# Attention products on 64-row halves of the array instead of 96 and 98 rows

**Trace summary.** One profiled execution on the slowest core, in us unless ns is written; L12 is line 12 of the kernel. 1 busy time (PEld: TensorE's weight loads), 2 busy tenths in 40 slices (PEclk: granted clock), 3 DMA queues, 4 the chain that ended last, 5 costly groups with the idle time before them and its releaser, 6 DMA issues.

```text
span 538.3 us, 7046 instructions
## 1 busy us (share of the span) xinstructions
PE 429.9 (80%) x2033; PEld 255.1 (47%) x2033; DVE 334.3 (62%) x776; ACT 275.4 (51%) x510; POOL 97.7 (18%) x220
## 2 busy tenths in 40 slices
PE   2848989997788999978779999699889987454843
PEld 0524635343435666635336566365355653142743
DVE  5368668575576877755378778656767741524643
ACT  3400557453458657562475657465736767142522
POOL 6980010000025210021051300110521012101000
PEclk9755889998998999979788999879889997856876
DMA  7697500560870044252800055147200000200001
GB/s 248 170 146 88 81 2 1 81 82 1 144 114 2 1 62 67 35 80 68 152 1 0 2 79 80 26 55 120 58 2 4 0 2 0 97 0 2 1 0 40
DMA packets 22329, 29.54 MB, mean 55 GB/s; under 512 B 3404, under 2 KB 12436, under 8 KB 22296
## 3 DMA queue, kind: packets, MB, share of 16 engines
q1 hardware_dynamic: 14640, 21.28, 25.4%
q10 hardware_dynamic: 7464, 7.87, 5.3%
q0 software_dynamic: 192, 0.01, 0.0%
HBM read 9.75 MB, written 2.10 MB: 22 GB/s over the span
## 4 chain that ended last, share of the span: by engine, by line
PE 42%; issue 27%; DVE 13%; POOL 8%; ACT 6%; DMA 2%; POOLq 0%; SPq 0%; DVEq 0%; ACTq 0%
PE w_ps L1066 13%; PE m_ps L1236 7%; PE y_ps L1264 6%; PE s_ps L1248 5%; PE w_ps L1089 4%; DVE negmax L991 3%; ACT zn L622 2%; DVE stats_last L745 2%; POOL at_lo L494 2%; PE m_ps L1066 1%; DMA k_stack<-qk_lo 1%; PE w_ps L1178 1%; POOL x_res L482 1%; DVE at_lo L881 1%; DVE yk L957 1%
## 5 line engine op out<-in xcount | busy, mean ns | idle before, releaser
L991 DVE TENSOR_REDUCE negmax<-m_ps 128x1 f32<-128x512 f32 x256 | 170.8, 684 | 112.6 <-PE m_ps L1236 111.9
L674 ACT ACTIVATE probs<-s_ps 128x512 f32<-128x512 f32 x256 | 148.0, 597 | 152.8 <-PE s_ps L1248 143.0
L1236 PE MATMUL m_ps<-k_stack,q_stack 96*128 96x512 f32 x256 | 127.6, 508 | 22.7 <-DVE negmax L991 15.2
L1248 PE MATMUL s_ps<-q_stack,k_stack 98*128 98x512 f32 x256 | 109.2, 430 | 14.4 <-ACT probs L674 10.1
L1236 PEld LDWEIGHTS m_ps<-k_stack,q_stack 96*128 96x128 f32 x256 | 53.2, 208 | 104.0 <-DVE negmax L991 74.0
L1264 PE MATMUL y_ps<-probs,v_aug 128*32 128x512 f32 x512 | 76.4, 666 | 0.0
L1248 PEld LDWEIGHTS s_ps<-q_stack,k_stack 98*128 98x128 f32 x256 | 51.3, 202 | 30.5 <-ACT probs L674 19.4
L427 POOL TENSOR_TENSOR newton_last<-rstd_last 128x4 f32<-128x4 f32 x27 | 5.4, 199 | 272.8 <-DVE rstd_last L761 271.4
L1089 PE MATMUL w_ps<-ident,zn 128*128 128x128 f32 x88 | 23.3, 373 | 26.7 <-ACT zn L622 24.4
L1089 PEld LDWEIGHTS w_ps<-ident,zn 128*128 128x128 f32 x88 | 14.5, 182 | 35.9 <-issue 26.2
L1066 PE MATMUL w_ps<-w_hi,at_hi 128*128 128x256 f32 (+1 forms) x76 | 25.6, 337 | 6.7 <-DVE at_lo L872 4.2
(11 more groups left out here) (242 smaller groups left out, 690.9 us busy)
## 6 DMA issues: line engine op xcount, KB each, us to landing
q_stack<-qk_hi SPq DMA_DIRECT2D x32, 128.0 KB
q_stack<-qk_lo SPq DMA_DIRECT2D x32, 128.0 KB
k_stack<-qk_hi SPq DMA_DIRECT2D x32, 128.0 KB
k_stack<-qk_lo SPq DMA_DIRECT2D x32, 128.0 KB
x_in<-in_x ACTq DMA_DIRECT2D x4, 512.0 KB, 5.7
x_res<-in_x ACTq DMA_DIRECT2D x4, 512.0 KB, 4.5
out<-x_res ACTq DMA_DIRECT2D x4, 512.0 KB, 3.0
embw<-in_L_cond_emb_w SPq DMA_DIRECT2D x1, 1024.0 KB, 7.6
```

The costliest lines, as they stand in the source:

```text
L674: act.activation(probs[:, k % 2, j, :], s_ps[j % 2][:, :], ACT.Exp).then_inc(S["exp"], 1)
L991: dve.tensor_reduce(negmax[:, g % 2, TT * j + t:TT * j + t + 1], m_ps[M_BANK[TT * h + t]][:, :], AX.X, ALU.max, negate=True).then_inc(S["m ...
L1236: pe.matmul(m_ps[M_BANK[TT * h + t]][:, :], qs[g][0:ROWS_SCORE, j, P * t:P * t + P], ks[g][0:ROWS_SCORE, j, :], start=True, stop=True).the ...
L1248: pe.matmul(s_ps[j % 2][:, :], ks[g][0:ROWS_SHIFTED, j, P * c:P * c + P], qs[g][0:ROWS_SHIFTED, j, :], start=True, stop=True).then_inc(S[" ...
```

**Timings so far.**

| what | before |
|---|---|
| median of three runs (lowest to highest) | 539.95 us (538.68 to 540.04) |
| the profiled execution's own time, its span | 540.0 us, 538.3 us |
| TensorE busy | 429.9 us, 80% |
| TensorE weight loads | 255.1 us, 47% |
| VectorE busy | 334.3 us, 62% |
| ScalarE busy | 275.4 us, 51% |
| GpSimd busy | 97.7 us, 18% |
| chain that ended last | PE 42%, issue 27%, DVE 13%, POOL 8%, ACT 6%, DMA 2% |
| mean granted TensorE clock | 0.872 |
| maxima products, 96x512, 256 of them | mean 508 ns |
| score products, 98x512, 256 of them | mean 430 ns |

**Task.**

```python
xn = layer_norm(x, norm_w, norm_b)
q = (xn @ q_w + q_b).reshape(Bx, Tx, H, -1)
k = (xn @ k_w + k_b).reshape(Bx, Tx, H, -1)
att = jnp.einsum('bnhl,bmhl->bnmh', q, k)
att = att + (1.0 - mask) * -1000000.0
att = jax.nn.softmax(att, axis=2)
v = ((xn @ v_w + v_b) * src_mask[:, :, None]).reshape(Bx, Tx, H, -1)
y = jnp.einsum('bnmh,bmhl->bnhl', att, v).reshape(Bx, Tx, Dx)
h = layer_norm(y, sb_norm_w, sb_norm_b) * (1.0 + scale) + shift
h = jax.nn.silu(h) @ out_w + out_b
return x + h
```

**Modification.** The stack of a head now holds three 16-row parts instead of four (the product of the two low parts is gone), two rows of mask and, for the scores, two rows of maxima: 50 and 52 rows. Two heads lie above each other, from partition 0 and from partition 64. In each place the maxima product reads one half of the partitions and the score product the other, and the halves swap from place to place. For this the order of the heads within a group, and of the maxima of a pair of heads, changes; every product of before still has its place. Filling a group takes 16 DMAs instead of 10, each q or k copy 64 KB instead of 128 KB, and a group's shift rows take 4 DMAs instead of 2. The stacks are set by 2 memsets of 128x1024 instead of 3 of 32x2048, and share no memory with the raw weights any more.

```diff
@@ -21,10 +21,11 @@
 
 
 
-ROW_MASK = 64
-ROW_MAX = 96
-ROWS_SCORE = 96
-ROWS_SHIFTED = 98
+HALF = 64
+ROW_MASK = 48
+ROW_MAX = 50
+ROWS_SCORE = 50
+ROWS_SHIFTED = 52
 
 
 
@@ -85,11 +86,14 @@
     EC = E // P
     HG = 4
     G = H // HG
+    PAIR = 2
+    HEAD_AT = (0, 2, 1, 3)
     PV_PLACE = 2
     M_BANKS = 5 - W_BANKS
     M_HEAD = 32
     LEAD = 6
     BIAS_LO = 32
+    FILL = 256
     assert T == 512 and D == H * DH == 256 and B == 4 and 2 * D == E
 
     ctx = ExitStack()
@@ -210,21 +214,19 @@
         fill = [sem(f"fill{g}") for g in range(G)]
 
 
-        early = ExitStack()
-        wraw = sb("wraw", [P, 3, KC, D], F32, early)
-        wperm = sb("wperm", [P, 2, KC, D], F32, early)
-        nrows = sb("nrows", [8, P], F32, early)
-        vrows = sb("vrows", [48, P], F32, early)
-        hrows_i = sb("hrows_i", [B * TT, P], I32, early)
-        hrows = sb("hrows", [B * TT, P], F32, early)
-        brow = sb("brow", [1, 3, D], F32, early)
-        bperm = sb("bperm", [1, 2, D], F32, early)
-        early.close()
+        wraw = sb("wraw", [P, 3, KC, D], F32)
+        wperm = sb("wperm", [P, 2, KC, D], F32)
+        nrows = sb("nrows", [8, P], F32)
+        vrows = sb("vrows", [48, P], F32)
+        hrows_i = sb("hrows_i", [B * TT, P], I32)
+        hrows = sb("hrows", [B * TT, P], F32)
+        brow = sb("brow", [1, 3, D], F32)
+        bperm = sb("bperm", [1, 2, D], F32)
 
         qs, ks = [None] * G, [None] * G
         for g in reversed(range(G)):
-            qs[g] = sb(f"q_stack{g}", [P, HG, T], F32R)
-            ks[g] = sb(f"k_stack{g}", [P, HG, T], F32R)
+            qs[g] = sb(f"q_stack{g}", [P, PAIR, T], F32R)
+            ks[g] = sb(f"k_stack{g}", [P, PAIR, T], F32R)
 
         late = ExitStack()
         wraw_late = sb("wraw_late", [P, 5, KC, D], F32, late)
@@ -274,7 +276,12 @@
         def regroup(ap):
 
 
-            return ap.rearrange("p (g h d) -> p g d h", g=G, h=HG)
+            return ap.rearrange("p (g h d) -> p g d h", h=PAIR, d=DH)
+
+        def max_at(h, place):
+
+            i = 2 * (h % HG // 2) + 1 - place % 2
+            return h // HG, i, 2 * (h % 2) + place // 2
 
         FILM_STEPS = 11
 
@@ -359,30 +366,42 @@
 
             def fill_group(b, g, at_start=False):
 
-                mc, part = g // 2, slice(64 * (g % 2), 64 * (g % 2) + 64)
+                mc = g // 2
+
+                def part(half):
+
+                    first = 64 * (g % 2) + PAIR * DH * half
+                    return slice(first, first + PAIR * DH)
+
                 if at_start:
 
-                    sp.wait_ge(stack_set, 3 * g + 3)
+                    sp.wait_ge(stack_set, 2 * g + 2)
                     sp.wait_ge(S["mrow_lo"], 1)
                 for r, src in enumerate((mrow_hi, mrow_lo)):
-                    sp.dma_start(words(ks[g][ROW_MASK + r:ROW_MASK + r + 1, :, :]),
-                                 words(src[:, :]).unsqueeze(1).broadcast_to([1, HG, T])).then_inc(fill[g], 16)
-                for stack, i, order in ((qs[g], 0, (qk_hi, qk_hi, qk_lo, qk_lo)),
-                                        (ks[g], 1, (qk_hi, qk_lo, qk_hi, qk_lo))):
+                    for half in range(2):
+                        row = HALF * half + ROW_MASK + r
+                        sp.dma_start(words(ks[g][row:row + 1, :, :]),
+                                     words(src[:, :]).unsqueeze(1).broadcast_to([1, PAIR, T])).then_inc(fill[g], 16)
+                for stack, i, order in ((qs[g], 0, (qk_hi, qk_hi, qk_lo)),
+                                        (ks[g], 1, (qk_hi, qk_lo, qk_hi))):
                     if at_start:
 
                         sp.wait_ge(S["qk_lo"], 2 * mc + i + 1)
                     for r, src in enumerate(order):
-                        sp.dma_start(words(stack[DH * r:DH * r + DH, :, :]), words(src[part, i, mc, :]))\
-                          .then_inc(fill[g], 16)
+                        for half in range(2):
+                            row = HALF * half + DH * r
+                            sp.dma_start(words(stack[row:row + DH, :, :]), words(src[part(half), i, mc, :]))\
+                              .then_inc(fill[g], 16)
 
             def shift_rows(b, g):
 
                 sp.wait_ge(S["c_lo"], at("c_lo", b, g + 1))
                 for r, src in enumerate((crow_hi, crow_lo)):
-                    dst = qs[g][ROW_MAX + r:ROW_MAX + r + 1, :, :]
-                    sp.dma_start(words(dst).rearrange("a h (t p) -> a (h t) p", p=P), words(src[:, :]))\
-                      .then_inc(c_in[g % 2], 16)
+                    for half in range(2):
+                        row = HALF * half + ROW_MAX + r
+                        sp.dma_start(words(qs[g][row:row + 1, :, :]).rearrange("a h (t p) -> a (h t) p", p=P),
+                                     words(src[PAIR * TT * half:PAIR * TT * half + PAIR * TT, :]))\
+                          .then_inc(c_in[g % 2], 16)
 
             def step(b, k, first, last):
                 if k in (0, 7, 9, 13) and not (last and k > 0):
@@ -393,7 +412,7 @@
                     sp.wait_ge(S["m_red"], at("m_red", b, TT * h + 1))
                     if first and k == 0:
 
-                        sp.wait_ge(stack_set, 12)
+                        sp.wait_ge(stack_set, 8)
                     fill_group(*{0: (b, 3), 7: (b + 1, 0), 9: (b + 1, 1), 13: (b + 1, 2)}[k])
                 if k in (2, 6, 10):
                     shift_rows(b, (k + 2) // 4)
@@ -505,12 +524,8 @@
 
             def stack_rows(g):
 
-                for i, (rows, value) in enumerate(((qs[g][ROW_MASK:ROW_MAX, :, :], 1.0),
-                                                   (ks[g][ROW_MASK:ROW_MAX, :, :], 0.0),
-                                                   (ks[g][ROW_MAX:ROWS_SHIFTED, :, :], 1.0))):
-                    pool.memset(rows.bitcast(F32), value).then_inc(stack_set, 1)
-
-                    pool.wait_ge(stack_set, 3 * g + i + 1)
+                for stack in (qs[g], ks[g]):
+                    pool.memset(stack[:, :, :].bitcast(F32), 1.0).then_inc(stack_set, 1)
 
             pool.wait_ge(ones_set, 3)
             piece("ls_next", 0, 0)
@@ -565,8 +580,8 @@
                     mc, i = n // 2, n % 2
                     if i == 0 and not (isinstance(b, int) and b == 0):
 
-                        act.wait_ge(fill[2 * mc], 160 * b)
-                        act.wait_ge(fill[2 * mc + 1], 160 * b)
+                        act.wait_ge(fill[2 * mc], FILL * b)
+                        act.wait_ge(fill[2 * mc + 1], FILL * b)
                     act.wait_ge(S["qk_mm"], at("qk_mm", b, n + 1))
                     act.activation(qk_hi[:, i, mc, :], w_now[:, :], ACT.Identity,
                                    bias=bias_cols[:, 2 * i + mc:2 * i + mc + 1]).then_inc(S["qk_hi"], 1)
@@ -650,7 +665,7 @@
             def load_mask(b):
                 if not isinstance(b, int) or b > 0:
 
-                    act.wait_ge(fill[G - 1], 160 * b)
+                    act.wait_ge(fill[G - 1], FILL * b)
                 act.dma_start(mrow[:, :], mask_BxS_ff1[bass.ds(b, 1), :]).then_inc(S["mrow_in"], 16)
 
             def load_last(b):
@@ -772,12 +787,12 @@
             dve.tensor_copy(cols[:, 0:8], y_ps[0][:, 0:8]).then_inc(cols_set, 1)
             dve.wait_ge(wqk_in, 32)
             for w in (Q0, K0):
-                dve.tensor_copy(wperm[:, w, :, :].rearrange("p c (g d h) -> p (c g) d h", g=G, d=DH),
-                                wraw[:, w, :, :].rearrange("p c (g h d) -> p (c g) d h", g=G, h=HG))\
+                dve.tensor_copy(wperm[:, w, :, :].rearrange("p c (g d h) -> p (c g) d h", h=PAIR, d=DH),
+                                wraw[:, w, :, :].rearrange("p c (g h d) -> p (c g) d h", h=PAIR, d=DH))\
                    .then_inc(perm_set, 1)
             dve.wait_ge(bias_in, 16 * 3)
             for i in range(2):
-                dve.tensor_copy(bperm[:, i, :].rearrange("p (g d h) -> p g d h", g=G, d=DH),
+                dve.tensor_copy(bperm[:, i, :].rearrange("p (g d h) -> p g d h", h=PAIR, d=DH),
                                 regroup(brow[:, i, :])).then_inc(perm_set, 1)
 
             def weight_lo(w):
@@ -845,7 +860,7 @@
 
                     if not (isinstance(b, int) and b == 0 and n == 0):
                         prev = 2 * b + (n - 1) // 2 + 1
-                        dve.wait_ge(c_in[(n - 1) % 2], 32 * prev)
+                        dve.wait_ge(c_in[(n - 1) % 2], 64 * prev)
                     dve.tensor_copy(crow_hi[:, :], w_now[0:HG * TT, 0:P]).then_inc(S["c_hi"], 1)
                     dve.wait_ge(S["c_hi"], at("c_hi", b, n + 1))
                     dve.tensor_tensor(crow_lo[:, :], w_now[0:HG * TT, 0:P], crow_hi[:, :].bitcast(F32),
@@ -983,12 +998,12 @@
 
             def maximum(b, h, t):
 
-                g, j = h // HG, h % HG
-                if j == 0 and t == 0 and not (isinstance(b, int) and G * b + g < 2):
+                g, i, tile = max_at(h, t)
```

(34 more changed lines are left out.)

**Forecast.** TensorE was taken to set the pace, with the maxima mostly waiting for PE. From 540 us, minus 16 on PE plus 2 at the start gave 526, taken as 529 us because latencies around waits absorb more; range 512 to 546.

**Effect.** Change in run time: +4.0%.

The changed kernel takes 559.81 us (558.82 to 561.34, four runs) against 539.32 us (533.95 to 540.04) for the kernel before on the same chip: ratio 1.040, interval 1.034 to 1.045, slower by 20.5 us. A ratio is formed from the runs within 1.5% of the fastest of their kernel, so where the runs of a kernel spread further the text gives their range. The profiled execution took 560.4 us, its span is 558.7 us, and the mean granted clock fell from 0.872 to 0.800.

What follows compares the result with a forecast made beforehand.

Steps and rivals of the forecast that it cites:

- Side by side: Each place's maxima and score products run at once in opposite halves, freeing 0.23 us at 256 places, 59 us at most.
- The price of a change of shape: On PE, 33 places a batch change array shape before and behind, at an estimated 0.1 us each: 26 us.
- the gain of 16 us: Half of the 33 us left on PE after shape changes, as other places wait for the reduce or otherwise.
- The way to a slower kernel that the prediction named: Changes between row halves and full array cost 0.2 us, 53 us against half of 59, ending near 553; slower 0.26.
- The start: First q and k copies: 12 transfers instead of 8, last starting 2.4 us later, fewer bytes; 2 us net added.
- The later copies: Copies after those at the start have steps of slack; no time was added for them.

**Why the prediction was wrong.**

The forecast was 529 us, faster, with a range of 512 to 546. The kernel took 559.8 us, against 539.3 us before.

**The main cause was not in the sum at all.** The sum had no term for TensorE's clock; it took the clock of before, a mean of 0.872, as given. The score and maxima products fill fewer rows of the array, and with fewer rows the kernel spends more time at 1.2 GHz. Taken alone in the kernel before, 66 and 68 rows instead of 96 and 98, with the full array, the same transfers and the same order, cost as much as the whole change: 564.1 us against 539.3, ratio 1.040 (interval 1.030 to 1.050), at a clock of 0.811 to 0.830, with 140.2 us of the steps at 1.2 GHz instead of 59.8 us. The whole change: 559.8 us, ratio 1.040, clock 0.800 to 0.818. The other way round, the changed kernel's transfers and order with full-array products of 96 and 98 rows take 546.9 us at 0.853 to 0.876, and with 65 rows 551.6 to 568.2 us at 0.809 to 0.831. (The results of these two are not the reference's; they show times alone.) By these, some 7.5 of the 20.5 us go with the transfers and the order, and some 13 us with the fewer rows in the two halves. In the changed kernel 34 of the 64 steps (16 in each batch) run at 2.4 GHz both before and after and take 190.7 and 191.6 us. The other 30 grow from 216.6 to 237.7 us, while their time at 1.2 GHz goes from 59.8 to 148.5 us.

A step shows it. Step 13 of the second batch has a wait of some 3 us on PE for the normalized rows (3.0 us before, 3.2 us after, 3.0 us with 66 and 68 rows alone), and the clock falls in it in all three kernels. Before, it is at 1.2 GHz for 7 us and back at 2.4 GHz when step 14 begins, which takes 3.4 us. After, it is at 1.2 GHz for 14 us, and step 14 runs at a mean of 0.56 and takes 4.5 us. With 66 and 68 rows alone it is at 1.2 GHz for 17 us, and step 14 takes 5.6 us. The Trainium skill ("TensorE: Matmul & The Clock Gate", part 1, the HAM clock gate) says that the slow state is the default and activity releases it. The traces agree with that for the waits. They add that products which kept PE as busy in the records (8.3 of 11.8 us in step 13 with 96 and 98 rows, 8.7 of 12.1 us with 66 and 68) were followed by a later return to 2.4 GHz when they had fewer rows. Why the rows matter, no run shows.

**Side by side: right.** The forecast said that the two products of a place may run side by side and free a slot of 0.23 us. In the trace of the changed kernel they start at the same instant (335.41 us both). Put into the same half they start 0.34 us apart, and the kernel takes 596.5 to 625.1 us. The Trainium skill ("TensorEngine Tiling (Array Packing)", Key Properties) says that tiles work independently, and the trace agrees.

**The price of a change of shape: named rightly, but mis-sized.** It was put at 0.1 us each, two per place with a full-array piece, 26 us in all against 59 us gained. (The sum took 33 such places for every batch; the trace of the kernel before has 21, 33, 33 and 26.) Measured at full clock between full-array products, the starts lie 0.33 us (to the pair), 0.42 us (behind it) and 0.34 us (to the second product behind it) apart, where a stream has 0.23: 0.40 us over the stream and not 0.2. With the slot that was freed, such a place takes 1.09 instead of 0.94 us. The place with the 32-column group gains a little. The Trainium skill ("TensorEngine Tiling (Array Packing)", Key Properties) says that a change of mode drains the engine; the gaps of 0.33 and 0.34 us agree with that. Gain and price cancel: steps 5 to 12 of the third batch, all at full clock, take 49.1 instead of 48.5 us. So the gain of 16 us is not there, but this term alone would have left the time about where it was. The way to a slower kernel that the prediction named, 0.2 us for each change and 553 us, has the right price and yet the wrong cause: its loss would be spread over all steps, and the steps at full clock do not show it. Its sum does not hold either: 53 us of cost against half of 59 us, and 2 us for the start, make 540 + 53 - 29.5 + 2 = 565.5 us and not 553. That it comes near the measured time is luck.

**The start: too dear.** 2 us were added for more and smaller transfers. The first exponential came 0.5 us later (53.9 instead of 53.4 us).

**The later copies: not free.** The forecast gave the copies that fill the stacks for the next batch steps of slack. The 16 transfers of a fill now stand ahead of the shift rows, the rows of negated maxima that a DMA brings into the stacks, in the same queue. In the first batch PE waits 8.8 us for these instead of 4.2. With the new transfers and the new order, but full-array products of 96 and 98 rows, the kernel is at 546.9 us, 7.5 us above the kernel before, and these waits are 10.4 us, 6.2 us more. How much of the 7.5 us is waiting and how much clock was not separated.

**What stays open.** That the clock, and not another effect of the rows, takes the time rests on two things: steps at full clock last as long with 66 and 68 rows as with 96 and 98 (48.5 us both for eight steps of the third batch, 187.4 and 186.4 us for the 34 steps that run at 2.4 GHz in both kernels), and extra full-array products in the waits, which are pure added work, raised the clock and made both kernels faster (559.8 to 553.1 us at 0.860 to 0.869, 539.1 to 535.1 us at 0.890 to 0.899). With those products in both, batches at the same clock take the same time in both kernels (219.3 and 220.2 us for the second and third), and the 18 us between them lie in the first and fourth, at 0.86 and 0.87 against 0.97 and 0.96; of these, 9.4 us are longer waits for the shift rows in the first batch. In the changed kernel the fewer rows and the two halves come together, and its clock of 0.80 to 0.82 was not taken apart between them; only the full-array runs change the rows alone. Of those on top of its transfers and order, the fastest with 65 rows is only 4.7 us above the median with 96 and 98; what carries the cause is the kernel before with 66 and 68 rows. No number of rows between 68 and 96 was tried.

**What to carry to other kernels.**

Before rows are cut from a product that costs the same with or without them, look at the granted clock: in this kernel, which hovers between the two levels with waits of a few microseconds in each batch, rows of ones against zeros cost no time at 2.4 GHz and still bought clock. Price a change between array shapes at both ends and in the middle, and set it against what running side by side frees in that same place; here a pair behind a pair took 0.34 us where two full-array products take 0.47, but a pair between full-array products took 0.15 us more than the two products it replaced. Compare two traces step by step at equal clock first: here this showed that the expected gain and its price had cancelled, and that the loss sat elsewhere.

**What the runs showed of the hardware.**

- Rows and clock: the same kernel with products of 96 and 98 rows was granted 0.854 to 0.882 in 13 runs, with 66 and 68 rows 0.811 to 0.830 in four. The rows taken away held only ones against zeros, so their values added nothing.
- Two products in the two halves start together: the next product of another shape starts 0.42 us behind them, and the next pair 0.34 us, as these lines of the changed kernel show, where one product after another in the full array takes 0.23 us each.

```profile
340.10 0.49 PE L1252 MATMUL m_ps<-k_stack,q_stack 50*128 50x512 f32 x1
340.10 0.72 PE L1265 MATMUL s_ps<-q_stack,k_stack 52*128 52x512 f32 x2
340.44 0.40 PE L1252 MATMUL m_ps<-k_stack,q_stack 50*128 50x512 f32 x1
```

- Two products one after the other in the same half start 0.34 us apart, also at full clock, against 0.23 us in the full array. Behind a change of shape the second product starts 0.34 us after the first in the full array too (335.83 and 336.17 us in the changed kernel).
- Adding 18 full-array products a batch in and ahead of waits made the kernel before faster: 535.1 us against 539.1, ratio 0.992 (0.989 to 0.995), at a clock of 0.890 to 0.899.
